# MLP down projection: the last 48 hidden rows as high and low halves of one full tile, two passes instead of three

**Trace summary.** One profiled execution on the slowest core, in us unless ns is written; L12 is line 12 of the kernel. 1 busy time (PEld: TensorE's weight loads), 2 busy tenths in 40 slices (PEclk: granted clock), 3 DMA queues, 4 the chain that ended last, 5 costly groups with the idle time before them and its releaser, 6 DMA issues.

```text
span 604.9 us, 9085 instructions
## 1 busy us (share of the span) xinstructions
PE 533.1 (88%) x3220; PEld 455.8 (75%) x3220; DVE 377.6 (62%) x656; ACT 265.4 (44%) x525; POOL 249.9 (41%) x237
## 2 busy tenths in 40 slices
PE   2989996899999968797999796689999989999994
PEld 1878885677667756686887585589999978988884
DVE  2738747699999997536062407677887635556252
ACT  5777567534444365415041502455655524133140
POOL 1351026999899955618051903000160015243251
PEclk9989998899999998999699978999999989999998
DMA  9000302000000023000000000000000000011011
GB/s 319 16 2 2 23 1 98 0 2 0 0 0 0 0 85 159 0 1 1 1 1 1 0 1 0 1 1 2 2 1 2 1 1 1 1 37 35 1 36 35
DMA packets 11597, 13.08 MB, mean 22 GB/s; under 512 B 5418, under 2 KB 9770, under 8 KB 11306
## 3 DMA queue, kind: packets, MB, share of 16 engines
q1 hardware_dynamic: 11562, 12.62, 6.4%
HBM read 10.35 MB, written 2.26 MB: 21 GB/s over the span
## 4 chain that ended last, share of the span: by engine, by line
PE 67%; DVE 11%; issue 7%; POOL 6%; ACT 5%; DMA 1%; DVEq 1%; ACTq 0%; SPq 0%; POOLq 0%
PE psum L1445 51%; PE psum L1767 5%; POOL act_low L701 3%; PE psum L1640 3%; PE psum L1754 2%; DVE work L1196 1%; PE psum L1486 1%; DVE work L1212 1%; DMA wide<-in_win 1%; POOL keys_low L723 1%; DVE hT_low L1087 1%; DVE work L1168 1%; DVE work L1203 1%; PE psum L1654 1%; DVE work L1192 1%
## 5 line engine op out<-in xcount | busy, mean ns | idle before, releaser
L701 POOL TENSOR_TENSOR act_low<-late,act_high 128x512 fp32r<-128x512 f32 (+1 forms) x48 | 69.4, 1449 | 40.4 <-ACT act_high L942 40.4
L934 ACT ACTIVATE late<-psum 128x512 f32<-128x512 f32 (+1 forms) x48 | 28.7, 598 | 127.5 <-PE psum L1445 127.5
L1256 DVE TENSOR_TENSOR late<-psum,stream 128x256 f32<-128x256 f32 x32 | 13.4, 425 | 76.5 <-PE psum L1445 69.8
L1282 DVE TENSOR_TENSOR late<-late,psum 128x512 f32<-128x512 f32 x44 | 30.0, 685 | 46.1 <-PE psum L1445 38.7
L1112 DVE SCALAR_TENSOR_TENSOR work<-psum,vec,work 128x509 f32<-128x509 f32 (+2 forms) x72 | 48.3, 740 | 0.0
L514 POOL TENSOR_SCALAR block_in_rstd<-cross_mean_var 128x4 f32<-128x4 f32 x4 | 0.8, 193 | 113.9 <-DVE cross_mean_var L1390 113.7
L514 POOL TENSOR_SCALAR block_rstd<-block_mean_var 128x4 f32<-128x4 f32 x8 | 1.6, 194 | 97.4 <-DVE block_mean_var L1265 97.4
L1445 PE MATMUL psum<-mlp_down_high,act_high 128*128 128x256 f32 x96 | 33.7, 352 | 8.1 <-POOL act_low L701 8.1
L1640 PEld LDWEIGHTS psum<-work 128*128 128x128 f32 x256 | 29.8, 191 | 14.0 <-DVE work L1196 12.1
L1445 PE MATMUL psum<-work 128*128 128x512 f32 (+2 forms) x86 | 36.5, 527 | 3.4 <-ACT work L895 2.5
L1445 PE MATMUL psum<-hT_high,ffn_gu_high 128*128 128x512 f32 x96 | 38.6, 402 | 0.5 <-DVE stream L1380 0.5
(11 more groups left out here) (218 smaller groups left out, 1639.0 us busy)
## 6 DMA issues: line engine op xcount, KB each, us to landing
stream<-in_x SPq DMA_DIRECT2D x4, 512.0 KB, 7.9
out<-late SPq DMA_DIRECT2D x4, 512.0 KB, 2.9
ffn_gu<-in_ffn_gu SPq DMA_DIRECT2D x1, 1536.0 KB, 7.9
mlp_gu<-in_mlp_gu SPq DMA_DIRECT2D x1, 1408.0 KB, 6.0
wide<-in_win SPq DMA_DIRECT2D x1, 768.0 KB, 5.7
mlp_down<-in_mlp_down SPq DMA_DIRECT2D x1, 768.0 KB, 4.2
ffn_down<-in_ffn_down SPq DMA_DIRECT2D x1, 768.0 KB, 9.3
wide<-in_win SPq DMA_DIRECT2D x1, 520.0 KB, 6.5
```

The source lines that it names most:

```text
L701: nc.gpsimd.tensor_tensor(act_low[0:rows, m, :], act[0:rows, m % 2, :], act_high[0:rows, m, :].bitcast(f32), ALU.subtract).then_inc(p.act_ ...
L934: nc.scalar.activation(silu_gate[0:rows, m % 2, :], bank(2 + 2 * (m % 2))[0:rows], ACT.Silu) \
L1256: nc.vector.tensor_tensor(summed[:, t, :], bank(down_bank(p, i, t), DIM), stream[:, BLOCK_TILES * i + t, :], ALU.add).then_inc(p.summed, 1)
L1282: nc.vector.tensor_tensor(act[:, m % 2, :], silu_gate[:, m % 2, :], bank(3 + 2 * (m % 2)), ALU.mult) \
```

**Old kernel.**

| | before |
|---|---|
| time, median of 3 | 608.55 us |
| the profiled execution's own time | 606.66 us |
| its span | 604.9 us |
| mean granted clock of TensorE | 0.953 |
| PE busy | 533.1 us (88%) |
| DVE busy | 377.6 us (62%) |
| ACT busy | 265.4 us (44%) |
| POOL busy | 249.9 us (41%) |
| MLP stage, from the trace | about 236 to 364 us of the span |

**Task.**

```python
INTER = 688
h = rmsnorm(h, post_norm_w)
h = jnp.einsum('bli,di->bld',
               jax.nn.silu(jnp.einsum('bld,id->bli', h, gate_w)) * jnp.einsum('bld,id->bli', h, up_w),
               down_w)
return residual + h
...
x = _layernorm(x + _L0_attn_ref(x, ...), axis=-1)
x = _layernorm(x + _L0_xattn_ref(x, ctx_1024, ctx_1024, ...), axis=-1)
x = _layernorm(x + _L0_ffn_ref(x, ...), axis=-1)
```

**Modification.** The last hidden tile keeps its six gate and up passes. Its silu, product and cast now take 64 rows instead of 48 (the 16 rows added hold zeros). The low rest of these rows is no longer made by GpSimd into act_low, but by VectorE into rows 64 to 127 of the same tile of act_high, which so holds the high half above the low half. The down weights of these 48 rows are laid out twice, at rows 0 and 64. The down projection then takes two full passes for this tile, stacked activations by high weights and stacked activations by low weights, and 17 passes for each token tile in all. It also has the product of low by low, which the three passes did not have. TensorE waits for GpSimd's five act_low tiles and for VectorE's operation, which has a semaphore of its own.

```diff
--- before.py
+++ after.py
@@ -368,6 +368,8 @@
                 self.gate_filled, self.up_filled = s("gate_filled"), s("up_filled")
                 self.silu_done, self.product_ready = s("silu_done"), s("product_ready")
                 self.act_high_ready, self.act_ready = s("act_high_ready"), s("act_ready")
+                if name == "mlp":
+                    self.rest_ready = s("rest_ready")
                 self.down_high_ready, self.down_low_ready = s("down_high_ready"), s("down_low_ready")
                 self.down_filled, self.summed = s("down_filled"), s("summed")
                 self.stats, self.mean_var = s("stats"), s("mean_var")
@@ -694,18 +696,17 @@
                 pool.wait_ge(high_ready, 1)
                 nc.gpsimd.tensor_tensor(low, whole, high.bitcast(f32), ALU.subtract).then_inc(low_ready, 1)
 
-            def act_remainder(p, i, m, full, rest):
+            def act_remainder(p, i, m):
 
                 pool.wait_ge(p.act_high_ready, PAIRS * i + m + 1)
-                rows = P if m < full else rest
-                nc.gpsimd.tensor_tensor(act_low[0:rows, m, :], act[0:rows, m % 2, :], act_high[0:rows, m, :].bitcast(f32),
+                nc.gpsimd.tensor_tensor(act_low[:, m, :], act[:, m % 2, :], act_high[:, m, :].bitcast(f32),
                                         ALU.subtract).then_inc(p.act_ready, 1)
 
             def mlp_remainder(i, m):
-                act_remainder(mlp, i, m, MLP_FULL, MLP_REST)
+                act_remainder(mlp, i, m)
 
             def ffn_remainder(i, m):
-                act_remainder(ffn, i, m, FFN_FULL, 0)
+                act_remainder(ffn, i, m)
 
             remainder(mlp.down_high_ready, mlp.down_low_ready, mlp_down_low, mlp_down, mlp_down_high)
             for i in range(BLOCKS):
@@ -722,7 +723,7 @@
                         pool.wait_ge(keys_high_ready, b + 1)
                         nc.gpsimd.tensor_tensor(keys_low[b], keys[b], keys_high[b].bitcast(f32), ALU.subtract) \
                             .then_inc(keys_low_ready, 1)
-                for m in range(2, PAIRS):
+                for m in range(2, MLP_FULL):
                     mlp_remainder(i, m)
             out_rstd(mlp, BLOCKS - 1)
 
@@ -942,10 +943,10 @@
                 nc.scalar.copy(act_high[0:rows, m, :], act[0:rows, m % 2, :]).then_inc(p.act_high_ready, 1)
 
             def mlp_gates(i, m):
-                gates(mlp, i, m, MLP_FULL, MLP_REST)
+                gates(mlp, i, m, MLP_FULL, REST_UP)
 
             def mlp_main(i, m):
-                act_main(mlp, i, m, MLP_FULL, MLP_REST)
+                act_main(mlp, i, m, MLP_FULL, REST_UP)
 
             def ffn_gates(i, m):
                 gates(ffn, i, m, FFN_FULL, 0)
@@ -1276,7 +1277,10 @@
             def hidden(p, i, m, full, rest):
 
                 dve.wait_ge(p.silu_done, PAIRS * i + m + 1)
-                need(dve, p.act_ready, PAIRS * i + m - 1)
+                if p is mlp:
+                    need(dve, p.act_ready, MLP_FULL * i + m - 1 if m else MLP_FULL * i)
+                else:
+                    need(dve, p.act_ready, PAIRS * i + m - 1)
                 if m < full:
                     dve.wait_ge(p.up_filled, full * i + m + 1)
                     nc.vector.tensor_tensor(act[:, m % 2, :], silu_gate[:, m % 2, :], bank(3 + 2 * (m % 2)), ALU.mult) \
@@ -1287,7 +1291,14 @@
                         .then_inc(p.product_ready, 1)
 
             def mlp_hidden(i, m):
-                hidden(mlp, i, m, MLP_FULL, MLP_REST)
+                hidden(mlp, i, m, MLP_FULL, REST_UP)
+
+            def mlp_rest_remainder(i):
+
+                dve.wait_ge(mlp.act_high_ready, PAIRS * (i + 1))
+                nc.vector.tensor_tensor(act_high[REST_UP:P, MLP_FULL, :], act[0:REST_UP, MLP_FULL % 2, :],
+                                        act_high[0:REST_UP, MLP_FULL, :].bitcast(f32), ALU.subtract) \
+                    .then_inc(mlp.rest_ready, 1)
 
             def ffn_hidden(i, m):
                 hidden(ffn, i, m, FFN_FULL, 0)
@@ -1314,7 +1325,7 @@
                 mlp_hidden(i, 2), mlp_hidden(i, 3)
                 if i < BLOCKS - 1:
                     split_low(mlp.hT_ready, mlp.hT_split, hT_high[(i + 1) % 2], hT_low[(i + 1) % 2], i + 1)
-                mlp_hidden(i, 4), mlp_hidden(i, 5)
+                mlp_hidden(i, 4), mlp_hidden(i, 5), mlp_rest_remainder(i)
 
             def query_low(i):
 
@@ -1655,20 +1666,24 @@
                                                    stream[:, BLOCK_TILES * i + t, k * P:(k + 1) * P], ident)
                     last.then_inc(filled, 1)
 
-            def down_pairs(weights, t, ms, full, rest):
-
-                rows = {m: P if m < full else rest for m in ms}
-                return [([a[0:rows[m], m, t * P:(t + 1) * P] for a in (act_high, act_low)],
-                         [w[0:rows[m], m, :] for w in weights]) for m in ms]
-
-            def down(p, weights, i, full, rest):
-
-                pe.wait_ge(p.act_ready, PAIRS * i + PAIRS)
+            def down(p, weights, i, full):
+
+                if p is mlp:
+                    pe.wait_ge(p.act_ready, MLP_FULL * (i + 1))
+                    pe.wait_ge(p.rest_ready, i + 1)
+                else:
+                    pe.wait_ge(p.act_ready, PAIRS * (i + 1))
                 pe.wait_ge(p.down_low_ready, 1)
+                high, low = weights
                 for t in range(BLOCK_TILES):
                     need(pe, p.summed, BLOCK_TILES * i + t - 1)
-                    split_product(bank(down_bank(p, i, t), DIM), down_pairs(weights, t, range(PAIRS), full, rest)) \
-                        .then_inc(p.down_filled, 1)
+                    out, tokens = bank(down_bank(p, i, t), DIM), slice(t * P, (t + 1) * P)
+                    passes = [pair for m in range(full) for pair in (
+                        (act_high[:, m, tokens], high[:, m, :]), (act_high[:, m, tokens], low[:, m, :]),
+                        (act_low[:, m, tokens], high[:, m, :]))]
+                    if full < PAIRS:
+                        passes += [(act_high[:, full, tokens], w[:, full, :]) for w in weights]
+                    product(out, passes).then_inc(p.down_filled, 1)
 
             def gate_up(p, high, low, i, m, full):
 
@@ -1690,13 +1705,13 @@
                 gate_up(mlp, mlp_gu_high, mlp_gu_low, i, m, MLP_FULL)
 
             def mlp_project(i):
-                down(mlp, (mlp_down_high, mlp_down_low), i, MLP_FULL, MLP_REST)
+                down(mlp, (mlp_down_high, mlp_down_low), i, MLP_FULL)
 
             def ffn_gate_up(i, m):
                 gate_up(ffn, ffn_gu_high, ffn_gu_low, i, m, FFN_FULL)
 
             def ffn_project(i):
-                down(ffn, (ffn_down_high, ffn_down_low), i, FFN_FULL, 0)
+                down(ffn, (ffn_down_high, ffn_down_low), i, FFN_FULL)
 
 
             pe.wait_ge(mlp_gu_loaded, 16)
@@ -1872,6 +1887,13 @@
     return np.ascontiguousarray(w.reshape(-1, P, w.shape[1]).transpose(1, 0, 2))
 
 
+def rest_twice(w):
+
+    rest = w[MLP_FULL * P:]
+    gap = np.zeros((REST_UP - MLP_REST, w.shape[1]), w.dtype)
+    return tiled(np.concatenate([w[0:MLP_FULL * P], rest, gap, rest, gap]))
+
+
 def gate_up_pairs(gate, up):
 
     full = gate.shape[0] // P
@@ -1913,7 +1935,7 @@
         "win": tiled(in_proj.T),
         "wout": tiled(a["L0_attn_out_proj_w"].T),
         "mlp_gu": gate_up_pairs(a["L0_attn_gate_w"], a["L0_attn_up_w"]),
-        "mlp_down": tiled(a["L0_attn_down_w"].T),
+        "mlp_down": rest_twice(a["L0_attn_down_w"].T),
         "wq": tiled(a["L0_xattn_Wq"].T),
         "wk": tiled(a["L0_xattn_Wk"].T),
         "wv": tiled(a["L0_xattn_Wv"].T),
```

**Effect.** New time over old: 0.9673, so faster.

| | before | after |
|---|---|---|
| time, median | 607.66 us (4 runs) | 587.68 us (4 runs, 586.63 to 589.87) |
| ratio, with 95% interval | | 0.9673 (0.9647 to 0.9699) |
| the profiled execution's own time | 606.66 us | 587.52 us |
| its span | 604.9 us | 585.8 us |
| mean granted clock of TensorE | 0.953 | 0.963 |

The kernel is 20 us faster. Of the kernel with the low rest moved and the 48-row passes kept (first experiment), the profiled execution was a slow one of 603.03 us, where its other four took 593.07 to 596.51 us; its granted clock was lower outside the stage looked at here (0.95 from 375 to 450 us, where the kernel after had 1.00 from 366 to 440 us) and 0.99 in it, so its rows are used for that stage alone.

A forecast was written before the change was run, and what follows sets the result against it. TensorE was taken as full in the gated MLP stage except where it waits for GpSimd ahead of down projections. Waits 5.8, passes 7.5, clock 6.5, less losses 1.8, gave 18 us: 590.5 us, range 585.5 to 598.5.

The forecast's parts named there:

- The waits of TensorE for GpSimd: Ahead of the first three down projections: release about 2.4 us earlier at two, the third's 1.02 us gone; 5.8 us.
- The clock: Behind the first two down projections' stalls: with stalls near 1 us, no clock fall; 6.5 us gained.
- The rival: In the down projections: the short 48-row passes, not the stalls, make the clock fall; no chance was given.
- The passes: In the down projection: 0.4 us saved per token tile, 16 tiles, plus a little for long first steps; 7.5 us.
- The losses: VectorE's wait for ScalarE's cast and added operation delay tile sums and the hand-over to the queries; 1.8 us lost.
- the way to the other side: New stalls ahead of the queries and later bring three half-clock stretches, eating the gain: 610 us; slower given 0.03.

The follow-up runs named there:

- first experiment: Kernel before, with VectorE making the low rest of the 48 rows, GpSimd's sixth subtraction gone and the three 48-row passes kept: 594.13 us, ratio 0.9787.

**Why the prediction was right.**

The main cause of the outcome: TensorE no longer stands 3.5 us ahead of each of the first two down projections, and the half clock that followed these stalls is gone. In the profiled executions (span 604.9 us before, 585.8 us after, 19.1 us less) the waits give 7.0 us and the clock 6.8 us; the passes of the down projection give 7.8 us, and some of it is lost again.

Right were the direction, the time (590.5 us was given, 587.68 us came), and the terms for the clock and for the passes. The term for the waits was sized by too little, since one of its two causes was missed. Two losses, one inside the changed stage and one behind it, came to 2.1 us where 1.8 us were given. The terms:

- **The waits of TensorE for GpSimd: forecast 5.8 us, measured 7.0 us.** They fell from 3.55, 3.54 and 1.02 us to 0.38 us each. The prediction said that the subtraction of the 48 rows leaves GpSimd and that TensorE is released that much earlier, with stalls near 1 us left. It also said that VectorE's added operation would be over before GpSimd's fifth subtraction; it ends 0.55 us behind it (278.26 and 277.71 us) and is what TensorE waits for now. What it missed: the two subtractions took 5.05 us only because VectorE's mixer sum of the next block (its additions to the residual stream, four operations and then one) ran beside them. With nothing changed but one wait that holds the mixer sum back until they are done, they took 2.52 us, TensorE waited 1.00 us, and the kernel took 598.85 us beside 609.06 us. The added operation of VectorE does the same without meaning to: it waits for ScalarE's cast and holds the mixer sum behind it, and GpSimd's remaining subtraction takes 1.29 us. With the subtraction of the 48 rows put back on GpSimd in the changed kernel, TensorE waited 1.45 us and the kernel took 591.19 us; so of the 3.16 us that a wait lost, about 1.1 us are the subtraction and 2.1 us the mixer sum that keeps away (taken in the other order, the mixer sum held back in the kernel before is 2.5 us, which leaves 0.6 us). With the added operation behind the mixer sum GpSimd's remaining subtraction took 2.46 us, the waits were 3.25 us again, mostly for VectorE's own queue, and the kernel took 593.83 us. The Trainium skill, "SBUF — State Buffer", section "Who interferes with whom", says that a VectorE instruction with two SBUF inputs contends with a GpSimd instruction that reads SBUF, and that the order of issue decides which of them blocks. The traces agree that the two get in each other's way: with the added operation behind the mixer sum, GpSimd's subtraction went from 1.29 to 2.46 us and the four operations of the mixer sum from 1.68 to 2.68 us. They do not bear out that the one issued first keeps its time: GpSimd's had started 0.05 us ahead there and was stretched all the same. In the kernel before, the four kept their 1.66 us beside GpSimd's subtractions, and only the last operation of the sum grew, from 1.23 to 2.17 us.

- **The clock: forecast 6.5 us, measured 6.8 us.** The prediction said that the half clock behind the first two projections' start (0.77 over 6.7 us and 0.50, the 1.2 GHz level, over 12.3 us) follows the stalls of 3.5 us and goes with them. It does. With the stalls of the kernel before filled by 56 useless passes and nothing else changed, the clock stayed at 1.00, the projections started no earlier, and the kernel took 602.08 us beside 608.08 us; from the first projection to the queries it needed 6.8 us less. The rival, that the short 48-row passes bring the clock down, is out: with the low rest moved to VectorE and the 48-row passes kept, the clock was 1.00 behind both projections. The Trainium skill, "TensorE: Matmul & The Clock Gate", section "What's actually happening", says that the throttled state is the default and that "activity releases the throttle"; these runs agree, as useless activity kept the clock up.

- **The passes: forecast 7.5 us, measured 16 x 0.49 = 7.8 us.** A token tile went from 2.51 to 2.02 us. The prediction took most of it from the long steps around the 48-row passes, and rightly: with a third full pass added a tile takes 2.16 us, so the pass that is gone is 0.14 us, and the change from 128 rows to 48 and back is 0.35 us, the larger part by far. The forecast took 0.4 us for each of 16 tiles from its rows, which is 6.4 us, and added 1.1 us for the long first step behind a change of rows without working it out; that step is there (0.22 us instead of 0.12 us in the trace before, once among the 14 steps that it called even). The Trainium skill, "TensorEngine Tiling (Array Packing)", section "Key Properties", says that changing the tiling mode drains TensorE; whether the change from 128 rows to 48 is such a change no run here shows. Keeping the 48-row passes but moving the low rest gave 594.13 us, so the passes are worth 6.5 us of the medians beside the rest.

- **The losses: forecast 1.8 us, measured 1.0 us in the MLP stage and 1.1 us behind it.** VectorE's wait and operation delay the hand-over to the queries by 0.2 us (from 2.6 to 2.8 us behind its last product of the stage) and make the transposes of the third block wait 0.8 us. Not foreseen as likely was that the same instructions in the query stage would run at a clock of 0.85 over 23 us instead of 0.92 over 21 us, 1.7 us more lost, of which the stretch just ahead, in the same stage, gives 0.6 us back. Whether the change causes this is not shown, as it was not tried and rests on one trace of each kernel. The prediction had named falls elsewhere as the way to the other side, as large as three stretches of 6 us; what came was less than a tenth of that.

Together: 7.0 + 6.8 + 7.8 - 1.0 - 1.1 = 19.5 us, against 19.1 us between the spans; the kernel after also came 0.4 us later to its first wait, in stages that the change leaves alone. That the time came within 3 us is in part luck: the waits were sized 1.2 us too small for a cause that was missed, and the late clock, which no term of the sum had, took 1.1 us the other way.

What stays open is why the clock fell for so different times behind stalls of 3.25 to 3.55 us: 0.77 over 6.7 us and 0.50 over 12.3 us in one execution, 0.75 over 6.8 us and 0.70 over 5.6 us in another. A price for a stall that is read from one trace can be off by 4 us for that reason.

**What to carry to other kernels.**

Ahead of a step that waits for GpSimd, look at what VectorE runs in the same microseconds: here one wait that held back VectorE's work on the next block was worth 10 of 609 us, half of the gain of the whole change. A stall of TensorE is to be priced with the half clock behind it (6.8 us here for two stalls, beside 6.3 us of waiting that went; 3.4 us behind two stalls of 3.25 us in another version), and a tail of few rows in a run of full passes with its changes of rows (0.35 us a tile, against 0.14 us for a pass): fill the tile, if two halves can share it.

**What was not expected of the hardware.**

- A wait added on VectorE, which held its mixer sum back until two subtractions of GpSimd were done, halved their time (5.05 to 2.52 us) and made the kernel 1.6% faster.
- VectorE pays too: its added operation on 64 rows took 1.02 us where it overlapped GpSimd's subtraction, and 0.68 to 0.69 us where it did not.
- 28 passes whose result is thrown away, put into each of two stalls, made the kernel 1.0% faster (ratio 0.9904, 0.9868 to 0.9939).
